# GpSimd computes 7 of the 16 input products of each scan slot, and B and C are broadcast in float32

## What was changed

Of the 16 products dt*u*B per slot, those of states 3, 5, 7, 9, 11, 13 and 15 are computed by GpSimd (three states ahead, between its products for y) into two buffers of its own, from a copy of the broadcast B that ScalarE makes out of bank 4; the other 9 stay on VectorE. The split into bf16 and residue is gone: B and C stay in float32, B also on the rows of C, and each broadcast is a float32 matmul over 32 rows of the array (64 to 95 for VectorE's B, 96 to 127 for C and GpSimd's B). C's ring has 4 buffers, the sums for y come two states behind rather than one, and the preparation of a slot loses two subtractions on VectorE and three casts on ScalarE.

```diff
 BIG = 1e30
 LEAD = 3.0 ** (-1 / 3)
 SERIES_BELOW = 1.0 / 64
-PD = 7
+PD = 5
 
 SKIP_AT = 12
 POOL_GATE_AT = 3
 PE_PIECE_AT = (0, 2, 4)
-ACT_PIECE_AT = (1, 2, 4, 6, 4, 7, 5, 7, 8, 9, 10, 11, 12, 13)
-DVE_PIECE_AT = (6, 11, 20, 22, 28, 29, 30)
+ACT_PIECE_AT = (1, 4, 6, 5, 7, 8, 9, 10, 11, 12, 13)
+DVE_PIECE_AT = (20, 22, 28, 29, 30)
+POOL_DRIVEN = (3, 5, 7, 9, 11, 13, 15)
+VEC_DRIVEN = (0, 1, 2, 4, 6, 8, 10, 12, 14)
+NP, NV = len(POOL_DRIVEN), len(VEC_DRIVEN)
+COPIES = SLOTS * (NS + NP) + 1
+VREPS = SLOTS * NV + 1
 
 V_PREG, V_PREB, V_POSTG, V_POSTB, V_NFW, V_G0, V_B0 = range(7)
...
         dbu = [scan_buffer(UW) for _ in range(2)]
         csb = [scan_buffer(TC) for _ in range(2)]
         prod = [scan_buffer(TC) for _ in range(2)]
-        ssmf = scan_buffer(TC)
-        bcs = [scan_buffer(184).bitcast(bf16)[:, 0:TC] for _ in range(2)]
+        ssm = [scan_buffer(TC) for _ in range(2)]
         dt_ = [scan_buffer(UW) for _ in range(2)]
         dtu = [scan_buffer(UW), sb("dtu1", [128, UW])[:, :]]
         SH = big2[:, :].rearrange("p (b s c) -> p b s c", b=2, s=SS)
         ZT = big2[:, :].rearrange("p (b g m) -> p b g m", b=2, m=128)
         hn2 = sb("hn2", [128, max(SLOTS * SW, BATCH * AW)])
+        dbup = [hn2[:, 1113 * i + 4:1113 * i + 4 + UW] for i in range(2)]
+        bsb = [hn2[:, 1113 * i + 738:1113 * i + 738 + TC] for i in range(2)]
+        csb += [hn2[:, 1113 * i + 4:1113 * i + 4 + TC] for i in range(2, 4)]
         LG = hn2[:, 0:AW * BATCH].rearrange("p (q b w) -> p q b w", q=2, b=2)
         nb = sb("nb", [128, 9 * TC])
         sq = [nb[:, i * TC:(i + 1) * TC] for i in range(3)]
...
@@ -274,6 +281,24 @@
             sp.wait_ge(stored, 96)
 
 
+        def c_at(l, s, n):
+
+            return COPIES * l + (NS + NP) * s + n + min(n // 2, NP) + 1
+
+        def bp_at(l, s, n):
+
+            return COPIES * l + (NS + NP) * s + n + POOL_DRIVEN.index(n)
+
+        def v_at(n):
+
+            return VEC_DRIVEN.index(n)
+
+        def ring_p(si, n):
+            return (NP * si + POOL_DRIVEN.index(n)) % 2
+
+        def ring_v(si, n):
+            return (NV * si + VEC_DRIVEN.index(n)) % 2
+
         def scan_pool(pool, l):
 
             with pool.Fori(0, 2) as bp:
@@ -283,16 +308,28 @@
                     for j in range(2 * NS):
                         n = j // 2
                         if j % 2 == 0:
-                            pool.wait_ge(ccopied, 193 * l + 16 * s + n + 1 + CR_CC)
+                            pool.wait_ge(ccopied, c_at(l, s, n) + CR_CC)
                         pool.wait_ge(y_acc, 32 * S + j - 3 + CR_YACC)
                         pool.wait_ge(scanned, 32 * S + 2 * l + j + 1 + CR_SCAN)
-                        nc.gpsimd.tensor_tensor(prod[j % 4], HB[:, j, :], csb[n % 2],
+                        nc.gpsimd.tensor_tensor(prod[j % 4], HB[:, j, :], csb[n % 4],
                                                 ALU.mult).then_inc(hc_done, 1)
                         if j == POOL_GATE_AT:
 
                             pool.wait_ge(y_out, 2 * S + CR_YOUT)
                             g = big1[:, ds((SLOTS + s) * UW, UW)]
                             nc.gpsimd.tensor_tensor(g, g, y1, ALU.mult).then_inc(gated, 1)
+                        m = n + 3
+                        if j % 2 == 1 and m in POOL_DRIVEN:
+
+                            if m == POOL_DRIVEN[0]:
+                                pool.wait_ge(pre_dve, PD * (13 * l + s) + 5)
+                            pool.wait_ge(ccopied, bp_at(l, s, m) + CR_CC)
+                            pool.wait_ge(scanned, 32 * S + 2 * l + 2 * m - 6 + CR_SCAN)
+                            nc.gpsimd.tensor_tensor(
+                                dbup[ring_p(si, m)].rearrange("p (h t) -> p h t", h=2),
+                                dtu[si % 2].rearrange("p (h t) -> p h t", h=2),
+                                bsb[ring_p(si, m)].unsqueeze(1).broadcast_to([128, 2, TC]),
+                                ALU.mult).then_inc(pool_dbu, 1)
             pool.wait_ge(y_out, 24 * (l + 1) + CR_YOUT)
             g = SG[:, 11 * UW:12 * UW]
             nc.gpsimd.tensor_tensor(g, g, y1, ALU.mult).then_inc(gated, 1)
...
+                    bank(7), mw[l][:, W_DT + 128 * (piece - 1):W_DT + 128 * piece], ssm[q],
                     start=True, stop=True)
             last.then_inc(pre_mm, 1)
 
         def rep_b(pe, l, s, n, q):
 
             S = 12 * l + s
-            pe.wait_ge(dbu_done, 16 * S + n + CR_DBU)
-            if n == 0 or n == NS:
-                pe.wait_ge(bc_cast, 3 * (13 * l + s + (n // NS)) + 3)
-            q = (q + n // NS) % 2
-            nc.tensor.matmul(bank(2), sel[:, n % NS:n % NS + 1].broadcast_to([128, 128]),
-                             bcs[q], start=True, stop=True).then_inc(brep, 1)
+            s2, n2 = s + n // NS, n % NS
+            pe.wait_ge(dbu_done, NV * (12 * l + s2) + v_at(n2) + CR_DBU)
+            if n2 == 0:
+                pe.wait_ge(pre_act, 3 * (13 * l + s2) + 2)
+            rows = slice(64, 96)
+            nc.tensor.matmul(bank(2), selc[rows, n2:n2 + 1].broadcast_to([32, 128]),
+                             ssm[(q + n // NS) % 2][rows], start=True, stop=True).then_inc(brep, 1)
 
         def rep_c(pe, l, s, n, q):
-            pe.wait_ge(ccopied, 193 * l + 16 * s + n + CR_CC)
-            q = (q + n // NS) % 2
-            m = NS + n % NS
-            nc.tensor.matmul(bank(4), sel[:, m:m + 1].broadcast_to([128, 128]),
-                             bcs[q], start=True, stop=True).then_inc(crep, 1)
+            s2, n2 = s + n // NS, n % NS
+            pe.wait_ge(ccopied, c_at(l, s2, n2) - 1 + CR_CC)
+            if n2 == 0:
+                pe.wait_ge(pre_act, 3 * (13 * l + s2) + 2)
+            rows = slice(96, 128)
+            m = NS + n2
+            nc.tensor.matmul(bank(4), selc[rows, m:m + 1].broadcast_to([32, 128]),
+                             ssm[(q + n // NS) % 2][rows], start=True, stop=True).then_inc(crep, 1)
+
+        def rep_bp(pe, l, s, n, q):
+            pe.wait_ge(ccopied, bp_at(l, s, n) - 1 + CR_CC)
+            rows = slice(96, 128)
+            nc.tensor.matmul(bank(4), selc[rows, n:n + 1].broadcast_to([32, 128]),
+                             ssm[q][rows], start=True, stop=True).then_inc(crep, 1)
 
         def sum_state(pe, l, s, n):
 
...
                         rep_c(pe, l, s, n + 1, q)
                         if n == 0:
                             rep_b(pe, l, s, 1, q)
-                        if n < NS - 1:
+                        if n % 2 == 0:
                             rep_b(pe, l, s, n + 2, q)
+                        if n + 3 in POOL_DRIVEN:
+                            rep_bp(pe, l, s, n + 3, q)
                         if n in PE_PIECE_AT:
-                            pre_pe(pe, l, s + 1, PE_PIECE_AT.index(n))
-                        if n >= 1:
-                            sum_state(pe, l, s, n - 1)
+                            pre_pe(pe, l, s + 1, 1 - q, PE_PIECE_AT.index(n))
+                        if n >= 2:
+                            sum_state(pe, l, s, n - 2)
+                    sum_state(pe, l, s, NS - 2)
                     sum_state(pe, l, s, NS - 1)
 
...
@@ -797,40 +845,32 @@
         def pre_act_piece(act, l, slot, q, piece):
 
             p = 13 * l + slot
-            half = piece % 2
+            half = (piece + 1) % 2
             cols = slice(half * TC, (half + 1) * TC)
             if piece == 0:
 
                 act.wait_ge(pre_mm, 3 * p + 1)
-                nc.scalar.activation(ssmf, bank(7), ACT.Identity).then_inc(pre_act, 1)
-            elif piece == 1:
-
...
+                act.wait_ge(pre_mm, 3 * p + piece + 1)
                 nc.scalar.activation(xdt[:, cols], bank(7), ACT.Identity,
                                      bias=col(l, M_DTB + half)).then_inc(pre_act, 1)
-            elif piece < 6:
-
-                rows = (slice(64, 128), slice(96, 128))[half]
...
@@ -848,14 +888,20 @@
 
         def copy_c(act, l, s, n):
 
-            act.wait_ge(crep, 193 * l + 16 * s + n + 1)
-            act.wait_ge(hc_done, 32 * (12 * l + s) + 2 * n - 2 + CR_HC)
-            nc.scalar.activation(csb[n % 2], bank(4), ACT.Identity).then_inc(ccopied, 1)
+            act.wait_ge(crep, c_at(l, s, n))
+            act.wait_ge(hc_done, 32 * (12 * l + s) + 2 * n - 6 + CR_HC)
+            nc.scalar.activation(csb[n % 4], bank(4), ACT.Identity).then_inc(ccopied, 1)
+
+        def copy_bp(act, l, s, si, n):
+
+            act.wait_ge(crep, bp_at(l, s, n))
+            act.wait_ge(pool_dbu, NP * (12 * l + s) + POOL_DRIVEN.index(n) - 1 + CR_PD)
+            nc.scalar.activation(bsb[ring_p(si, n)], bank(4), ACT.Identity).then_inc(ccopied, 1)
...
+                        if n + 2 in POOL_DRIVEN:
+                            copy_bp(act, l, s, si, n + 2)
                         for piece, at in enumerate(ACT_PIECE_AT):
                             if at == n:
                                 pre_act_piece(act, l, s + 1, 1 - q, piece)
...
@@ -1083,49 +1131,38 @@
 
 
```

(107 more changed lines are left out.)

## The computation

```python
proj = jnp.einsum('bth,eh->bte', h, inproj_w)
u, gate = (proj[..., :D], proj[..., D:])
...
ssm = jnp.einsum('btd,ed->bte', u, xproj_w)
dt_r, Bm, Cm = (ssm[..., :R], ssm[..., R:R + N], ssm[..., R + N:])
dt = jax.nn.softplus(jnp.einsum('btr,dr->btd', dt_r, dtproj_w) + dtproj_b)
A = -jnp.exp(A_log)
...
dA = jnp.exp(dt[..., None] * A)
dBu = (dt * u)[..., None] * Bm[:, :, None, :]

def step(h, inp):
    dA_t, dBu_t, C_t = inp
    h = dA_t * h + dBu_t
    return (h, jnp.einsum('bdn,bn->bd', h, C_t))
...
return ys.swapaxes(0, 1) + u * Dp
```

## The kernel as it stood

| | before |
|---|---|
| median of 3 runs | 1960.07 us (1954.33 to 1962.94) |
| the profiled execution: its time, its span | 1951.05 us, 1948.9 us |
| TensorE busy | 1449.9 us (74%) |
| VectorE busy | 1441.9 us (74%) |
| ScalarE busy | 1040.0 us (53%) |
| GpSimd busy | 810.5 us (42%) |

### Its profile

The page is one execution under the profiler, slowest core; times in us unless marked ns, Lnnn a source line. Parts: engine busy times, 40 slices in busy tenths (PEclk is TensorE's granted clock), DMA queues, the critical chain, the costliest instruction groups (busy, mean ns, idle before and its releaser), DMA issues.

```text
span 1948.9 us, 25273 instructions
## 1 busy us (share of the span) xinstructions
PE 1449.9 (74%) x5768; PEld 772.1 (40%) x5768; DVE 1441.9 (74%) x2052; ACT 1040.0 (53%) x2097; POOL 810.5 (42%) x804
## 2 busy tenths in 40 slices
PE   8767667666667678666666666676759969999959
PEld 4433333333333334333333333333433328569732
DVE  1339999999999963499999999999445462831256
ACT  0656666666666645666666666666234433501124
POOL 0006667666667640266676666766400010000000
PEclk9989999999999999899999999999979986997779
DMA  6000000000000000000000000000100000001000
GB/s 253 1 0 1 1 1 1 1 2 1 1 1 1 0 1 0 1 1 1 1 1 1 2 1 1 1 2 1 46 1 1 1 0 1 1 1 40 1 1 24
DMA packets 3755, 19.16 MB, mean 10 GB/s; under 512 B 1369, under 2 KB 2393, under 8 KB 2649
## 3 DMA queue, kind: packets, MB, share of 16 engines
q1 hardware_dynamic: 3611, 17.60, 2.5%
HBM read 16.47 MB, written 1.13 MB: 9 GB/s over the span
## 4 chain that ended last, share of the span: by engine, by line
PE 34%; DVE 32%; issue 16%; ACT 9%; POOL 7%; DVEq 1%; POOLq 0%; DMA 0%; ACTq 0%
DVE big L1127 12%; DVE big L1153 10%; ACT psum L846 6%; POOL nb L289 5%; PE psum L355 5%; PE psum L661 3%; PE psum L405 2%; PE psum L466 2%; PE psum L481 2%; DVE big L1310 2%; PE psum L651 2%; PE psum L442 2%; PE psum L386 2%; PE psum L677 2%; PE psum L707 2%
## 5 line engine op out<-in xcount | busy, mean ns | idle before, releaser
L1153 DVE TENSOR_TENSOR_SCAN big<-psum,big 128x367 f32<-128x367 f32 x768 | 700.6, 944 | 5.0 <-ACT psum L846 3.4
L289 POOL TENSOR_TENSOR big<-big 128x367 f32<-128x367 f32 x384 | 390.7, 1020 | 416.2 <-DVE big L1153 397.3
L846 ACT ACTIVATE psum<-big,mw 128x367 f32<-128x367 f32 x776 | 440.6, 568 | 136.2 <-DVE big L1153 94.1
L289 POOL TENSOR_TENSOR nb<-big 128x367 f32<-128x367 f32 x384 | 363.2, 946 | 170.1 <-DVE big L1153 162.9
L386 PE MATMUL psum<-big,sel 128*128 128x367 bf16 x386 | 128.4, 333 | 338.0 <-DVE big L1127 332.3
L405 PE MATMUL psum<-nb,cst 128*128 128x367 f32 x768 | 279.0, 480 | 24.1 <-POOL nb L289 24.1
L405 PE MATMUL psum<-big,cst 128*128 128x367 f32 x768 | 283.0, 480 | 0.7
L853 ACT ACTIVATE big<-psum 128x367 f32<-128x367 f32 x386 | 183.3, 475 | 179.2 <-PE psum L393 104.1
L386 PEld LDWEIGHTS psum<-big,sel 128*128 128x128 bf16 x386 | 37.2, 96 | 527.7 <-DVE big L1127 517.3
L1127 DVE TENSOR_TENSOR big<-big,psum 128x734 f32<-128x734 f32 x192 | 172.2, 897 | 8.6 <-PE psum L386 6.1
L1127 DVE TENSOR_TENSOR big<-dtu,psum 128x734 f32<-128x734 f32 x192 | 172.2, 897 | 6.2 <-PE psum L386 5.8
(11 more groups left out here) (220 smaller groups left out, 2111.0 us busy)
## 6 DMA issues: line engine op xcount, KB each, us to landing
big<-in_x SPq DMA_DIRECT2D x4, 2176.0 KB, 18.5
mw<-in_mw SPq DMA_DIRECT2D x2, 852.0 KB, 17.9
big<-in_e SPq DMA_DIRECT2D x1, 1682.5 KB, 7.0
big<-in_e SPq DMA_DIRECT2D x1, 1364.0 KB, 6.6
out_h<-H SPq DMA_DIRECT2D x6, 183.5 KB, 1.9
big<-in_inp SPq DMA_DIRECT2D x1, 1024.0 KB, 16.5
big<-in_mphi SPq DMA_DIRECT2D x1, 768.0 KB, 10.6
big<-in_w SPq DMA_DIRECT2D x1, 289.1 KB
```

The costliest lines, as they stand in the source:

```text
L289: nc.gpsimd.tensor_tensor(prod[j % 4], HB[:, j, :], csb[n % 2], ALU.mult).then_inc(hc_done, 1)
L846: nc.scalar.activation(decay_bank(si, j), dt_[q][:, half * TC:(half + 1) * TC], ACT.Exp, scale=col(l, M_A + half * NS + n)).then_inc(da_re ...
L1153: nc.vector.tensor_tensor_scan(HB[:, j, :], decay_bank(si, j), dbu[n % 2][:, half * TC:(half + 1) * TC], 0.0 if first else HB[:, j, TC - 1 ...
```

## Measured

The kernel now needs 11.2% more time.

| | before | after |
|---|---|---|
| median | 1959.68 us (4 runs, 1954.33 to 1962.94) | 2178.92 us (4 runs, 2173.59 to 2182.25) |
| ratio | | 1.1119, 95% interval 1.1083 to 1.1155 |
| profiled execution: span | 1948.9 us | 2179.8 us |
| TensorE busy | 1449.9 us (74%) | 1918.9 us (88%) |
| VectorE busy | 1441.9 us (74%) | 1343.9 us (62%) |

The kernel became 219 us slower. The first fence holds groups of the page of the changed kernel that answer to the earlier trace rows: L1195 is a scan, L432 the broadcast of C, L422 that of B for VectorE, L438 that of B for GpSimd, L893 ScalarE's copy of C.

The account below looks back on a forecast made before the run. No engine was to need the old slot's time, TensorE coming nearest at about 46.2 us; with waits a slot of about 46.7 us, 1.7 less than 48.4, over 24 slots 41 us less: 1920 us, between 1850 and 2030.

Parts of the forecast that it names:

- That step: TensorE, scans: a float32 broadcast priced at 0.74 us, so 32 broadcasts per slot go from 10.6 to 23.6 us.
- the overlap: TensorE, scans: the 9 broadcasts for VectorE may run beside C's on other rows and give back some 2 us.
- the sum: Per scan slot: engine needs plus waits give about 46.7 us, 1.7 less than 48.4; over 24 slots 41 us less.
- The engines' loads: Needs per scan slot: VectorE about 42.1 us, GpSimd 43.3, TensorE about 46.2 if nothing overlaps.
- the waits between them: Scans: three engines near one another with short rings; waits eat part of the gain, slot about 46.7 us.
- The intended gain: VectorE, scans: 7 of 16 products dt*u*B leave it, 0.897 us each, 6.3 us per slot.
- The other side: TensorE stands 0.8 us at each of 7 bank-4 broadcasts for GpSimd: 51.8 us per slot, about 2040 us; slower 0.38.

## Afterwards

### Why the prediction was wrong

The main cause of the loss is the 32-row shape of the broadcasts. With the changed kernel's broadcasts made over all 128 rows, and nothing else different, it took 1999.55 us (one run) in place of 2178.92: 179 of the 219 us lost. With GpSimd's products put back on VectorE, the same exchange of shapes took it from 2050.18 to 1990.73 us. The shape acted in two ways: TensorE lost time at each change between 32 and 128 rows, and its granted clock was lower. By the estimate below, the clock is the larger part.

- **The forecast of 1920 us (range 1850 to 2030) and a gain failed.** It had priced a 32-row broadcast like a 128-row one, 0.74 us, and let its overlap with another give back some 2 us per slot. That step is the wrong one, the overlap's sign too, and the lower clock that came with the shape had no term at all. In TensorE's list broadcasts of 32 rows alternate with sums of 128, four changes of shape per two states, and at full clock two states took 5.93 us against 5.15 with 128 rows, about 0.2 us per change. The two sums of a state show it: they took 1.44 us between 32-row matmuls, 1.23 between 128-row ones, and 1.32 to 1.34 with one change, when only the lone broadcasts of C were made over 128 rows. "TensorEngine Tiling (Array Packing)" in the Trainium skill, under "Key Properties", says that a change of tiling mode, not just of tile, drains TensorE. The trace agrees: at a change the weight load began with its matmul, without one about 0.3 us ahead of it. From 300 to 700 us the weight loads for C stood 65.1 us with no wait that the profile shows; with 128 rows it was 3.3.
- **The overlap was real and worth nothing here.** C and B did start together (574.27 us both, in the changed kernel's trace). But the next broadcast needs the bank from which ScalarE still copies C, and TensorE stood 0.56 us for it; one after the other, B fills that time, and GpSimd's broadcast came 1.35 us after C in place of 1.44.
- **The granted clock had no term in the sum.** Before, it was 1.00 in nearly every slot. Here are the changed kernel and the one with all broadcasts over 128 rows from 300 to 700 us (the columns are the stretch, its length, the busy time of TensorE, its weight loads, VectorE, ScalarE and GpSimd, the granted clock, the DMA share and GB/s):

```profile
300.00:700.00 400.00, 361.50 (x993) 153.32 (x994) 301.75 (x328) 226.01 (x483) 302.93 (x285) 0.91 0.00 1
```
```profile
300.00:700.00 400.00, 370.43 (x1125) 206.18 (x1124) 347.23 (x370) 253.75 (x546) 343.06 (x321) 0.99 0.00 1
```

  The clock of the whole profiled execution was 0.881 over 2179.8 us with 32 rows, 0.944 over 1997.7 us with 128, and 0.943 over 1948.9 us before: 259, 112 and 111 us of full clock that were not granted. The difference of 147 us between the first two is an estimate of the most that the lower clock can hold of the 179, as if TensorE had set the pace in all that time. The rest, some 32 us or more, is left for the changes of shape. That is less than the 150 us that 0.78 us for each two states would make over 24 slots of 16 states: with 128 rows other waits in the slot take part of it back (in one slot 0.81 us for ScalarE and 0.59 for GpSimd, ahead of single broadcasts and sums). A best slot agrees: 54.5 us at a clock of 0.94 against 49.1 at 1.00, of which up to 3.3 us (0.06 times 54.5) are the clock and some 2 us are left. With GpSimd's products back on VectorE the lower clock seems to hold nearly all of the 59 us: the 32-row slots with a clock of 1.00 took 48.0 and 48.9 us, those on 128 rows mostly 48.0 to 48.9. The two sums of one state in the changed kernel (start, length in us), once at half clock and once at full:

```profile
562.99 2.56 PE L450 MATMUL psum<-big,cst 128*128 128x367 f32 x4
...
570.70 1.40 PE L450 MATMUL psum<-big,cst 128*128 128x367 f32 x4
```

  One fall, in 2 us stretches of the changed kernel:

```profile
430.00:432.00 2.00, 0.86 (x6) 0.38 (x4) 1.64 (x2) 0.90 (x3) 0.00 (x0) 1.00 0.00 0
432.00:434.00 2.00, 2.00 (x5) 1.17 (x4) 2.00 (x4) 0.48 (x1) 1.75 (x2) 0.55 0.00 0
434.00:436.00 2.00, 2.00 (x4) 0.50 (x2) 0.75 (x1) 0.92 (x2) 2.00 (x3) 0.50 0.00 0
...
456.00:458.00 2.00, 2.00 (x7) 0.83 (x6) 0.00 (x0) 0.67 (x2) 2.00 (x3) 0.97 0.00 0
```

  TensorE worked mainly on 32 rows from 429 us on and waited 1.14 us for VectorE at the turn from one slot to the next; then the clock was at half, 1.2 GHz of 2.4, until about 456 us, and the slot cut from 436.3 us on took 66.3 us. Every slot has such a turn, with 128 rows as well, and there nine of ten slots kept a clock of 1.00. That the shape brings the lower clock is shown by the two pairs (0.91 and 0.99 with GpSimd's products, 0.94 and 0.99 without, from 300 to 700 us); why it does is not, and it is not the only way to it: the kernel with the bf16 split put back and GpSimd's products kept has no 32-row matmul in its scans, and had 0.91 as well.
- **The engines' loads were right, for 128 rows; the waits between them were not.** The forecast for TensorE was 46.2 us per slot if nothing overlaps, for GpSimd 43.3, for VectorE 42.1; with 128-row broadcasts and a clock of 1.00, 45.8 to 45.9, about 43 and 42.6 to 43.8 us were measured. But three engines near to one another cost more waits than allowed for: the slot took 49.1 us where 46.7 were forecast. So even without the 32-row shape the kernel was 40 us slower than before, inside the range but not a gain.
- **The intended gain came nowhere.** VectorE's 7 products of 0.897 us were to be worth 6.3 us per slot. With 128-row float32 broadcasts they are worth nothing: 1999.55 us with GpSimd's products, 1990.73 without, with TensorE 92 to 93% busy either way (370 and 369 of 400 us). With the bf16 split put back and GpSimd's products kept, TensorE has room (285 of 400 us), but GpSimd slows VectorE: the first step of dt took 3.78 us in place of 0.92, VectorE was busy 47.1 us per slot against 46.9 before, and the kernel took 2017.78 us. "SBUF — State Buffer" in the Trainium skill, under "SBUF: two separate sides", says that a VectorE instruction with two SBUF inputs and a GpSimd instruction that reads SBUF exclude each other: whichever starts first holds a shared pair of ports for its whole length. The trace agrees: a step of dt that began 0.15 us after a product of GpSimd took 2.39 us and ended 0.79 us after the product's end.
- **The other side, as the prediction had named it, was not the main cause.** It gave 2040 us if TensorE stood 0.8 us at each of GpSimd's 7 broadcasts, which share a bank with C. The stands were 0.56 us; moved behind the sums they came back as 0.64 us ahead of the next broadcast of C, and that kernel took 2414.03 us, with a clock of 0.78. GpSimd's products with their 7 broadcasts cost 9 us with 128 rows (1990.73 to 1999.55) and 129 us with 32 (2050.18 to 2178.92); how much of the 129 are the stands and how much the lower clock was not taken apart.

What stays open, beside the reason for the lower clock: the 33 us by which float32 broadcasts on 128 rows without GpSimd's products (1990.73 us) exceed the kernel before. It holds the float32 passes, the longer ring of C and the later sums together; they were not tried one by one.

### What to carry to other kernels

Before small matmuls are put on a part of the array's rows, look at what stands beside them in TensorE's list: a shape that alternates with full-height matmuls paid about 0.2 us per change here and went with a lower granted clock, while a one-hot column of a 128-row identity broadcast the same row without either. Read the granted clock of a slot before you call it a slot at full speed: the best ones here had 0.93 or 0.94. Overlap on separate row tiles counts only if the next instruction doesn't wait for one of the two anyway. And a product moved from VectorE to GpSimd relieved VectorE here only as far as its other SBUF instructions weren't lengthened by the busier GpSimd; read their mean times as well as their number.

### What was not expected of the hardware

- A change between 32 and 128 rows cost about 0.2 us at full clock (0.78 us for four), with the weight load beginning only with its matmul.
- The granted clock was 0.91 with the broadcasts on 32 rows, 0.99 with the same broadcasts on 128 rows, and 0.78 with the 32-row broadcasts for GpSimd moved behind the sums (all from 300 to 700 us).
- One instruction of VectorE, 128x734 from SBUF to SBUF, took 3.78 us on average beside GpSimd's products in the kernel with the bf16 split put back, and 0.92 us before; in the changed kernel it took 1.11 us.
